# An edge stage in two phases, with the attention mixer built and applied inside it

### Which function is being tuned?

```python
edge_index = jnp.stack([src, dst])
xn = _layernorm(x, axis=-1)
x = x + _L0_gnn_ref(xn, W, b, edge_index) + _L0_mix_ref(xn[None], qkv_weight, proj_weight, proj_bias)[0]
x = x + _L0_ffn_ref(_layernorm(x, axis=-1)[None], Wg, W1, W2)[0]

# _L0_gnn_ref, 6250 nodes of 512 values, 100000 edges sorted by dst, and a loop for each node
norm = dinv[src] * dinv[dst]
out = segment_sum((X @ W)[src] * norm[:, None], dst, num_segments=N) + b
return jnp.where(out >= 0, out, 0.01 * out)

# _L0_mix_ref, 16 heads of 32
q, k = relu(x @ Wq.T), relu(x @ Wk.T); v = x @ Wv.T        # then split in heads
v_pad = concatenate([v, ones], -1)
vk = einsum('bnhc,bnhd->bhcd', v_pad, k)                    # needs the k and v of every node
vk_q = einsum('bnhd,bhcd->bnhc', q, vk)
return (vk_q[..., :-1] / (vk_q[..., -1:] + 1e-15)).reshape(B, N, C) @ proj_weight.T + proj_bias
```

### What was edited?

The edge stage gives each node tile three groups in place of four, so that q, k and v go beside the first 147 groups. Then the mixer is built among three groups, and it is applied to one node tile beside each of the last 46 groups (and 3 tiles without a group); in this phase VectorE does the whole denominator, ScalarE copies the product out of PSUM, and it is stored to a new DRAM array `mix_rows`. The stage behind it, now `combine`, loads x and `mix_rows`, makes the graph product alone, and adds up. The sum of k with v of a tile moves behind the first group of the next tile. The diff, cut to its core:

```diff
+def edge_tiles(eng, body):
+
+    assert NT % 4 == 1
+    body(0, 0)
+    with eng.Fori(0, NT // 4 - 1) as j:
+        for n in range(1, 5):
+            body(4 * j + n, n)
+    for t in range(NT - 4, NT):
+        body(t, (t - 1) % 4 + 1)
+
+
...
+def combine(nc, sb_in, ps_in, sem, turns, settle, acc, stats, w_t, w_plain, ident, dinv_down, x, mix_rows, out, b_gnn, b_proj,
+            w1, w2, w1_parts, w2_parts):
...
+        gnn_w = [w[:, :, 0:D] for w in w_t]
+        x_rows = [w_plain[0][:, b, D:2 * D] for b in range(4)]
+        m_rows = [w_plain[0][:, b, 2 * D:3 * D] for b in range(4)]
...
+                def load_rows(t, b):
                     sp.wait_ge(x2_set, t + 1)
                     r = rows_of(t)
-                    sp.dma_start(x_rows[b][0:r, :], x[bass.ds(t * P, r), :]).then_inc(x_loaded[b], 16)
+                    sp.dma_start(x_rows[b][0:r, :], x[bass.ds(t * P, r), :]).then_inc(rows_loaded[b], 16)
...
+                staggered(sp, (3, later_rows), (0, store), first=store_and_load, turns_of_first=NEXP)
...
+                staggered(pool, (2, add_bias), (0, add_up), first=low_unit, turns_of_first=NEXP)
...
+                def turn_sum(t, b):
                     pe.wait_ge(a_set, t + 1)
-                    turn(pe, ps_a, a_rows, ident[:, :]).then_inc(turned, 1)
+                    pe.wait_ge(lo_set, t + 1)
+                    turn(pe, ps_a[b % 2], a_rows, ident[:, :]).then_inc(turned, 1)
...
                 def multiply(t, b):
...
+                    pe.wait_ge(lo_set, t + 3)
+                    pe.wait_ge(g_set, t + 1)
                     product(pe, ps_gnn[b % 2][:, :], a_t[b % 2], gnn_w).then_inc(gnn_done, 1)
...
-                staggered(pe, (1, turn_both), (0, multiply))
+                staggered(pe, (1, turn_sum), (0, multiply))
...
+                def low_part(t, b):
+                    dve.wait_ge(hi_set, t + 1)
+                    dve.tensor_tensor(a_t[b % 2][1][:, :, :].rearrange("p c n -> p (c n)"), ps_a[b % 2][:, :],
+                                      a_t[b % 2][0][:, :, :].bitcast(F32).rearrange("p c n -> p (c n)"), ALU.subtract
+                                      ).then_inc(lo_set, 1)
 
...
                 def add_products(t, b):
-                    dve.wait_ge(mixed, t + 1)
+                    dve.wait_ge(rows_loaded[b], (t - b) * 8 + 32)
                     dve.wait_ge(x_biased, t + 1)
-                    dve.tensor_tensor(x_rows[b][:, :], x_rows[b][:, :], ps_mix[b % 2][:, :], ALU.add).then_inc(h_step, 1)
+                    dve.tensor_tensor(x_rows[b][:, :], x_rows[b][:, :], m_rows[b][:, :], ALU.add).then_inc(h_step, 1)
                     dve.wait_ge(gnn_done, t + 1)
...
+                staggered(dve, (2, low_part), (1, add_products), (0, moments))
...
+            k_all, qk, m_rows = v, k, [q, k_sum]
             ps_turn = ps("ps_turn", [P, 512])
             ps_qv, ps_k, ps_kv = ps("ps_qv", [P, 512]), ps("ps_k", [P, 512]), ps("ps_kv", [P, 512])
+            ps_mix = [ps(f"ps_mix{b}", [P, 512]) for b in (0, 1)]
...
+
+                    sp.wait_ge(q_ready, NT)
+                    sp.dma_start(proj_rows, w_proj.rearrange("(r p) d -> p r d", p=P)).then_inc(proj_loaded, 16)
+                    sp.wait_ge(v_ready, NT)
+                    sp.wait_ge(q_stored, 16 * NT + 16)
+
+                    def load_q(t, b):
+                        if not isinstance(t, int) or t >= 4:
+                            sp.wait_ge(q_turned, t - 3)
+                        sp.dma_start(q_ring[b], q_rows[bass.ds(t * P, P), :]).then_inc(q_loaded[b], 16)
+                        if isinstance(t, int) and t == 3:
+                            sp.wait_ge(mixer_summed, C)
+                            sp.dma_start(gnn_raw, w_gnn.rearrange("(c p) d -> p c d", p=P)).then_inc(gnn_loaded, 16)
+
+                    def store_mix(t, b):
+                        sp.wait_ge(m_set, t + 3)
+                        sp.dma_start(mix_rows[bass.ds(t * P, P), :], m_rows[b % 2][:, :]).then_inc(m_stored[b % 2], 16)
+
+                    staggered(sp, (4, load_q), (0, store_mix))
...
+                    def heads(t):
                         pe.wait_ge(k_set, t + 1)
                         pe.wait_ge(v_set, t + 1)
                         for c in range(C):
@@ -1624,15 +1573,90 @@
                                 last.then_inc(group_summed, 1)
                         last.then_inc(kv_summed, 1)
 
-                    node_tiles(pe, tile)
+                    def tile(t, n):
+                        def sum_next(i):
+                            sum_group(GPA * t + i, (GPA * n + i) % GPT, (t - n) // 4 * GPA + (GPA * n + i) // GPT + 1)
+
+                        pe.wait_ge(xn_set, t + 1)
+                        turn(pe, ps_turn, x_rows[n % 2], ident[:, :]).then_inc(xn_turned, 1)
+                        sum_next(0)
+                        if n:
+                            heads(t - 1)
+                        pe.wait_ge(xn_lo_set, t + 1)
+                        product(pe, ps_qv[:, :], xn_t, [w[:, :, q_part] for w in w_t],
+                                began=None if n else group_summed).then_inc(q_ready, 1)
+                        sum_next(1)
+                        product(pe, ps_k[:, :], xn_t, [w[:, :, k_part] for w in w_t],
+                                began=group_summed).then_inc(k_ready, 1)
+                        sum_next(2)
+                        pe.wait_ge(q_set, t + 1)
+                        product(pe, ps_qv[:, :], xn_t, [w[:, :, v_part] for w in w_t],
+                                began=group_summed).then_inc(v_ready, 1)
+
+                    edge_tiles(pe, tile)
...
+                    def mixer_rows(c):
+                        half = D // 2
+                        for n in (0, 1):
+                            cols = slice(n * half, (n + 1) * half)
+                            last = pe.matmul(mixer_banks[c][:, cols], kv_heads[:, c, :], proj_t[:, c, cols],
+                                             start=True, stop=True)
+                            if n == 0 and c % 2 == 0:
+                                last.then_inc(group_summed, 1)
+                        last.then_inc(mixer_summed, 1)
+
+                    pe.wait_ge(proj_loaded, 16)
+                    turn_proj(0)
+                    turn_proj(1)
+                    sum_at(GPA * NT)
+                    heads(NT - 1)
                     pe.matmul(ps_kv[:, :], zeros[:, :], one_hot[:, 0, :, :].bitcast(BF16).rearrange("p e n -> p (e n)"),
                               start=False, stop=True, skip_group_check=True).then_inc(kv_summed, 1)
+                    pe.wait_ge(k_added, NT + 1)
+                    pe.matmul(ps_qv[:, :], ones[:, :], k_sum[:, :], start=True, stop=True).then_inc(k_all_summed, 1)
+                    turn_proj(2)
+                    turn_proj(3)
+                    sum_at(GPA * NT + 1)
+                    pe.wait_ge(heads_set, 1)
+                    pe.wait_ge(proj_copied, C)
+                    mixer_rows(0)
+                    mixer_rows(1)
+                    sum_at(GPA * NT + 2)
+                    mixer_rows(2)
+                    mixer_rows(3)
+
+                    def turn_q(t, b):
+                        pe.wait_ge(q_divided, t + 1)
+                        if not isinstance(t, int) or t > 0:
+                            pe.wait_ge(q_lo_set, t)
+                        turn(pe, ps_turn, q_ring[b], ident[:, :]).then_inc(q_turned, 1)
+
+                    def multiply(t, b):
+                        if not isinstance(t, int) or FIRST_B + t < NG:
+                            sum_group(FIRST_B + t, (FIRST_B + b) % GPT, (FIRST_B + b) // GPT + (t - b) // 4 + 1)
+                        pe.wait_ge(q_lo_set, t + 1)
+                        pe.wait_ge(m_set, t + 1)
+                        product(pe, ps_mix[b % 2][:, :], xn_t, mixer, began=group_summed).then_inc(mixed, 1)
+
+                    turn_q(0, 0)
+                    pe.wait_ge(mixer_lo_set, C)
+                    staggered(pe, (0, lambda t, b: (multiply(t, b), isinstance(t, int) and t == NT - 1 or
+                                                    turn_q(t + 1, (b + 1) % 4))))
...
+                    def high_part(t, b):
+                        act.wait_ge(q_turned, t + 1)
+                        act.copy(xn_t[0][:, :, :].rearrange("p c n -> p (c n)"), ps_turn[:, :]).then_inc(q_hi_set, 1)
+
+                    def copy_mix(t, b):
+                        act.wait_ge(mixed, t + 1)
+                        act.wait_ge(m_stored[b % 2], (t - b % 2) * 8 + 16)
+                        act.copy(m_rows[b % 2][:, :], ps_mix[b % 2][:, :]).then_inc(m_set, 1)
+
+                    high_part(0, 0)
                     act.wait_ge(q_stored, 16 * NT + 16)
+                    act.wait_ge(k_all_summed, 1)
+                    staggered(act, (0, lambda t, b: (isinstance(t, int) and t == NT - 1 or high_part(t + 1, (b + 1) % 4),
+                                                     copy_mix(t, b))))
```

(118 more changed lines are left out.)

173 lines of the change are left out of this document (65 added, 108 removed).

### What did one profiled run look like?

The page is one execution under the profiler, slowest core; times in us unless marked ns, Lnnn a source line. Parts: engine busy times, 40 slices in busy tenths (PEclk is TensorE's granted clock), DMA queues, the critical chain, the costliest instruction groups (busy, mean ns, idle before and its releaser), DMA issues. The chain is left out here.

```text
span 2239.6 us, 39888 instructions
## 1 busy us (share of the span) xinstructions
PE 1857.0 (83%) x9915; PEld 1333.2 (60%) x9916; DVE 1291.8 (58%) x2829; ACT 548.3 (24%) x1031; POOL 1333.1 (60%) x1227
## 2 busy tenths in 40 slices
PE   1770688898989999999999599999877888888985
PEld 1660355555655555565665477777655277777774
DVE  3798444444545545555555599999856534444443
ACT  0654111111111111111111233332133244444442
POOL 1213677777777777777776277775420066666665
PEclk9999999999999999999999799999989589999998
DMA  4404777777777777777776366663244068888886
GB/s 146 144 10 185 234 237 232 232 234 237 235 233 231 235 237 231 235 233 237 230 232 204 113 219 221 220 216 113 80 146 165 1 120 167 164 174 171 170 171 103
DMA packets 163108, 413.96 MB, mean 185 GB/s; under 512 B 22797, under 2 KB 26894, under 8 KB 161018
## 3 DMA queue, kind: packets, MB, share of 16 engines
q0 software_dynamic: 86784, 262.32, 45.3%
q1 hardware_dynamic: 62862, 125.54, 16.4%
q10 hardware_dynamic: 13420, 25.65, 3.1%
HBM read 317.47 MB, written 95.95 MB: 185 GB/s over the span
## 5 line engine op out<-in xcount | busy, mean ns | idle before, releaser
L1564 POOL DMA_INDIRECT gathered<-gather_table,src_col x784 | 750.6, 957 | 288.4 <-issue 224.6
L1596 PE MATMUL ps_sum<-gathered,one_hot 128*128 128x512 f16 x1952 | 458.5, 382 | 83.8 <-DMA gathered<-gather_table,src_col 42.7
L1678 DVE TENSOR_SCALAR one_hot<-iota,tile_start,dst_col 128x128 bf16 x976 | 246.7, 338 | 243.8 <-issue 243.6
L1596 PEld LDWEIGHTS ps_sum<-gathered,one_hot 128*128 x1952 | 175.8, 98 | 326.3 <-issue 143.9
L1666 DVE TENSOR_TENSOR acc<-acc,ps_sum x245 | 168.3, 687 | 242.3 <-PE ps_sum L1596 240.2
L948 POOL DMA_INDIRECT rows<-token_rows,take_from x100 | 99.6, 996 | 218.5 <-POOLq L530 149.0
L962 POOL DMA_INDIRECT out<-y,add_to x96 | 156.3, 1628 | 67.1 <-DMA out<-y,add_to 35.7
L156 PE MATMUL ps_qv<-w_qkv_thi,xn_tlo 128*128 128x512 f32 x392 | 171.5, 437 | 0.0
L156 PE MATMUL ps_h<-x_thi,w_t 128*128 128x256 f32 x848 | 162.2, 285 | 3.0 <-issue 1.5
L156 PE MATMUL ps_qv<-w_qkv_thi,xn_thi 128*128 128x512 f32 x392 | 153.5, 392 | 0.0
L156 PE MATMUL ps_qv<-w_qkv_tlo,xn_thi 128*128 128x512 f32 x392 | 153.1, 391 | 0.0
(11 more groups left out here) (328 smaller groups left out, 3717.5 us busy)
## 6 DMA issues: line engine op xcount, KB each, us to landing
w_parts<-w_two SPq DMA_DIRECT2D x32, 512.0 KB, 3.6
w_t<-w_parts SPq DMA_DIRECT2D x16, 1024.0 KB, 8.1
token_rows<-rows_d SPq DMA_DIRECT2D x7, 1799.0 KB, 7.4
gathered<-gather_table,src_col POOLq DMA_INDIRECT x784, 3.8
q_rows<-q ACTq DMA_DIRECT2D x49, 256.0 KB, 3.8
proj_rows<-q_rows SPq DMA_DIRECT2D x49, 256.0 KB, 3.9
x_rows_b<-in_x SPq DMA_DIRECT2D x48, 256.0 KB
proj_t<-in_x SPq DMA_DIRECT2D x48, 256.0 KB, 3.8
```

What stands on the lines that cost most here:

```text
L1564: pool.indirect_dma_start(ring[:, g, e, :, :].rearrange("p a d -> p (a d)"), None, table, bass.IndirectOffsetOnAxis(src_col[:, at:at + 1], ...
L1596: last = pe.matmul(ps_sum[:, half, :], one_hot[:, half, e, :], ring[:, g, e, part, :], start=e == 0 and part == 0, stop=e == GE - 1 and pa ...
L1678: last = dve.tensor_scalar(one_hot[:, half, e, :], iota[:, :], start, dst_col[:, bass.ds(at * GE + e, 1)], ALU.add, ALU.is_equal)
```

### What were the times without the change?

| what | value |
|---|---|
| time, median of 3 runs | 2241.65 us |
| time of the profiled execution | 2241.27 us |
| its span | 2239.6 us |
| first to last gather issued | 234.8 to 1223.1 us |
| last sum of the edge stage added | 1235.6 us |
| first and last `acc` written by `mix` | 1282.0 and 1620.6 us |
| TensorE busy, share of the span | 83% |
| VectorE, GpSimd, ScalarE busy | 58%, 60%, 24% |

### What was expected?

TensorE was to bound the first phase, VectorE the second, transfers the graph stage's first 32 tiles. Edges end near 1402, plus 13 and 222, near 1637 us against 1622 before, giving 2254 us, between 2205 and 2288.

### Did it help?

The kernel now needs 1.3% more time.

The changed kernel takes 2272.29 us (median of 4 runs, 2267.04 to 2274.55) where the kernel before takes 2242.17 us (4 runs): a ratio of 1.0131, 95% interval 1.0111 to 1.0151. It is slower by 30 us. The profiled execution's span went from 2239.6 to 2270.1 us.

What follows compares the result with a forecast made beforehand.

Steps and rivals of the forecast that it cites:

- the graph stage: Stage behind the edges: 4.9 us a tile in the first 32 tiles, then 3.8, about 222 us.
- First phase: Edge groups beside q, k and v: TensorE needs 16.4 us a tile, above the gathers' 15.1; 49 tiles, about 803 us.
- Building the mixer among three groups: Between the edge stage's two phases: building the mixer among three groups takes about 23 us.
- Second phase: Edge groups beside the mixer's product: VectorE about 7.1 us, TensorE near 6; 340 us with the last three tiles.
- the strongest way to the other side: Second phase's VectorE chain hides behind TensorE at 6.3 us a tile, first phase runs at 16.1; about 2200 us.
- The passage: Between edge stage and graph stage: the latter starts some 13 us later, with its weights split last.
- the floor of an engine and of the transfers: Graph stage's first 32 tiles: GpSimd's three operations want about 4.2 us a tile, transfers can't go below 4.7.
- The forecast's own ends of the stage: The graph stage was to end near 1637 us, where the stage before ended at 1622.

### Why was the prediction wrong?

Forecast was a slightly slower kernel, 2254 us between 2205 and 2288; it came out at 2272.29 us, in the range and on the forecast side, but the loss was 30 us where 12 were forecast. What failed is the size of the graph stage, 222 us forecast and 243.4 measured. The steps ahead of it missed by -17, +11, 0 and +3 us, which cancelled by luck.

**The main cause of the loss is the expert weights' work in the stage behind the edges.** Before, this stage needed 7.1 us a tile of VectorE (busy 332 of 348 us), and the loading, splitting and storing of expert weights in 32 of its 49 tiles cost nothing: with that work nearly left out, the kernel before took 1.0023 times its time. The change takes the mixer's half out of the stage, and then the same work sets the tile: 5.43 us, where the tiles without it take 3.8. With it nearly left out of the changed kernel too, this took 1.0012 times the kernel before, in place of 1.0131. How it does so was shown by swapping one order on SyncE: asking for the next rows ahead of the weights' store and load, at the same bytes, gave 4.72 us a tile, a graph stage of 222 us and a ratio of 1.0050, close to the 0.55% that were forecast. GpSimd's wait for these rows fell from 24.0 to 0.2 us. It is a loop over two tiles: GpSimd's subtraction, SyncE's issues in program order, 3.9 us until the rows are in, GpSimd's bias, sum and subtraction again, 10.6 us.

**Why nothing is won elsewhere.** The change moves matmuls and removes none of weight. It fills TensorE in the first phase, three edge groups a tile beside q, k and v (idle 11 of 786 us, where the edge stage had 86 us idle), and leaves it idle in the second, the mixer's product beside one edge group a tile, where VectorE sets 6.94 us a tile. With four of VectorE's denominator operations left out, the second phase took 276.1 us in place of 340.3, with TensorE busy 271.8 of them.

Step by step:

- *First phase, TensorE's need of 16.4 us a tile, above the gathers' 15.1: about 803 us.* It took 786.1, 16.0 a tile; right in mechanism, 17 us too long.
- *Building the mixer among three groups: 23 us.* It took 34.3, hardly less than the 37.2 it took alone. TensorE waited 3.6 and 6.1 us for one-hots which VectorE builds only behind the parts of the mixer and a denominator, and the granted clock averaged 0.85 over the stretch. Undersized by 11 us; with four of the denominator's operations left out it took 28.2 us, so some 6 of the 11 came from these.
- *Second phase, VectorE at about 7.1 us a tile: 340 us.* It took 340.3. That VectorE sets it is shown; the strongest way to the other side, VectorE hidden behind TensorE at 6.3 us, did not happen. The first phase ran at 16.0 us, about the 16.1 which that way assumed. TensorE's own need, put near 6 us, was 5.6 once VectorE no longer held it up.
- *The passage, 13 us.* It took 16.1, with the weights' split, 4.2 us on ScalarE and VectorE, alone in it.
- *The graph stage, the graph product and the sums behind the edges: 4.9 us a tile for 32 tiles and 3.8 for the rest, about 222 us.* **This is the step that failed.** The last 17 took 3.8, but the first 5.43, and the stage 243.4 us. I took the floor of an engine and of the transfers (4.2 and 4.7 us) for the time and added 0.2. The floors were near the truth: with the order swapped, the tile went down to 4.72 us with the transfers at a share of 0.98, and with four buffers each for the raw and the split weights besides to 4.65 at 0.97, a little below the 4.7 that I had called the least. But nothing ran at its floor, since a chain of issue order, landing and GpSimd went round in 10.6 us for two tiles. GpSimd's operations were mis-sized besides. I put the three at 4.2 us together; in the kernel before they took 1.73, 1.30 and 1.31 us (4.3), in the changed kernel 1.35, 1.74 and 1.65 (4.7).
- *The time.* The forecast's own ends of the stage, 1637 and 1622 us, differ by 15 us and give 2257 us, where 2254 was written: a slip of 3 us that changes nothing here.

The groups behind the sizes of GpSimd's operations, in `mix` before (1345 to 1500 us) and then with one of VectorE's in the graph stage after (1421.8 to 1590.1 us); the number behind the comma is the mean in ns:

```profile
L290 POOL TENSOR_TENSOR proj_t<-proj_t,b_proj_rows 128x512 f32<-128x512 f32 x21 | 36.3, 1727 | 0.0
L300 POOL TENSOR_TENSOR w_two<-gnn_raw,w_two 128x512 fp32r<-128x512 f32 x22 | 28.9, 1313 | 0.0
...
L296 POOL TENSOR_TENSOR acc<-proj_t,g 128x512 f32 (+1 forms) x22 | 28.5, 1298 | 36.0 <-DVE g L427 36.0
```

```profile
L277 POOL TENSOR_TENSOR acc<-w_plain_hi,g 128x512 f32 (+1 forms) x31 | 54.1, 1744 | 0.0
...
L281 POOL TENSOR_TENSOR w_two<-w_raw,w_two 128x512 fp32r<-128x512 f32 x31 | 51.1, 1649 | 0.0
...
L336 DVE TENSOR_TENSOR w_plain_hi<-w_plain_hi 128x512 f32<-128x512 f32 x31 | 42.3, 1363 | 0.0
```

VectorE's addition once more, in the same stage with four buffers of both kinds:

```profile
L336 DVE TENSOR_TENSOR w_plain_hi<-w_plain_hi 128x512 f32<-128x512 f32 x31 | 22.1, 712 | 0.0
```

The sum and the subtraction took 1.30 and 1.31 us before and 1.74 and 1.65 after, at the same shapes, while the bias fell from 1.73 to 1.35. VectorE's addition of x and the mixer's product, 0.66 us when the product came from PSUM, takes 1.36 us now that both come from SBUF. It is not the source alone: with four buffers of both kinds it reads the same two tensors in 0.71 us, when GpSimd waits for rows beside it. In the changed kernel they run at the same time, and what starts second takes longer. At 1503.69 us GpSimd's bias starts and takes 1.28 us; VectorE's addition starts beside it at 1503.77 and takes 1.75; GpSimd's sum starts beside that at 1504.94 and takes 1.74:

```profile
1503.69 1.28 POOL L271 TENSOR_TENSOR w_plain_hi<-w_plain_hi,b_proj_rows 128x512 f32<-128x512 f32 x1 [1.05 <-DMA w_plain_hi<-mix_rows]
1503.77 1.75 DVE L336 TENSOR_TENSOR w_plain_hi<-w_plain_hi 128x512 f32<-128x512 f32 x1
...
1504.94 1.74 POOL L277 TENSOR_TENSOR acc<-w_plain_hi,g 128x512 f32 x1
```

The Trainium skill says in "GPSIMD Engine Reference", section 1 "Specifications", that GpSimd's SBUF interfaces are shared with VectorE, and contended by VectorE's instructions with two SBUF inputs; the trace agrees with it. The price of it in the loop is known for one operation: where the subtraction took 1.30 us in place of 1.65, with four buffers, a tile took 5.2 us in place of 5.43.

The waits misled, too: the longest in the stage, 112 us of ScalarE for raw weights, cost nearly nothing. With four buffers of both kinds it vanished, and the tile still took 5.21 us; the 0.2 us that it lost go with the shorter subtraction. GpSimd's 24 us for the rows, a fifth of that, was the one in the loop.

### What carries over to other kernels?

When half of a stage's work is moved away, what had run in the shadow of the other half becomes the stage: size it first, by its own loop of issue order, landing and in-order engines, and not only by the busy time of its parts. On a queue that issues in program order, ask for what the next tile waits for ahead of anything that itself waits for a slower side job. And a move that only fills an engine's gaps must be priced in both places: here 75 us of TensorE's idle time were filled, and some 108 us opened elsewhere.

### What did the runs show of the hardware that was not expected?

- Transfers of SyncE's queue alone reached 331 GB/s at a share of 0.98 (1.57 MB in 4.72 us), and with GpSimd's subtraction made short a load of 256 KB still took near 4 us to land, at a share of 0.95. So a median landing time near 4 us doesn't tell whether the queues are near full: in the kernel before it was 3.8 to 3.9 us at 0.66 too.
- GpSimd and VectorE slowed each other where both read two tensors from SBUF: 1.30 to 1.74 us on one side, 0.71 to 1.36 us on the other. In the kernel with the rows asked for first the cost went to another of GpSimd's operations (the bias took 1.71 us, the sum 1.29), and with four buffers the subtraction was spared (1.30 us): in these traces the price falls on whichever starts while such an operation of the other engine runs.
- TensorE's granted clock averaged 0.62 in the 16 us passage ahead of the graph stage, in which it was busy 2.3 us, and the first product of the stage ran at 0.63 us a matmul in place of 0.39, the lower of the two levels (1.2 GHz).
